# Where the third weighted burst of an attention turn stands on TensorE

## What was changed

The third burst (key tile 2) of a group goes from the end of its turn to the next turn, behind that turn's first transposed and plain scores and directly ahead of the fourth burst. It does so in the six turns of the loop; the last two groups keep their order. All waits stay as they are.

```diff
@@ -1451,15 +1451,17 @@
                     scores(i + 2, 3 * kt, 3 * kt + 1)
                     scores_t(i, kt, 1)
                     scores(i + 2, 3 * kt + 1, 3 * kt + 3)
-                    if kt >= 1:
+                    if kt in (1, 2):
                         weighted(i, kt - 1)
                     if kt == 0 and i >= 1:
+                        weighted(i - 1, QT - 2)
                         weighted(i - 1, QT - 1)
                     if kt == 1 and i >= 1:
                         o_transposes(i - 1)
             i = NG - 2
             scores_t(i, 0, 0)
             scores_t(i, 0, 1)
+            weighted(i - 1, QT - 2)
             weighted(i - 1, QT - 1)
             max_transposes(NG - 1)
             attn_transposes(0)
```

## The computation

```python
w = jnp.einsum('bhqd,bhkd->bhqk', q, k)
w = w / jnp.sqrt(jnp.float32(dh))
bias = jnp.tril(jnp.ones((T, T), dtype=w.dtype))
w = w * bias - NEG_BIG * (1.0 - bias)
w = jax.nn.softmax(w, axis=-1)
a = jnp.einsum('bhqk,bhkd->bhqd', w, v)
```

## Where the time went without the edit

| what | value |
|---|---|
| median of 3 runs | 178.13 us (178.12 to 179.08) |
| the profiled execution | 178.0 us, span 176.3 us |
| TensorE busy over the span | 157.8 us (89%) |
| VectorE, ScalarE, GpSimd busy | 133.6, 110.1, 90.6 us |
| one turn of the loop, 63.54 to 72.03 us | 8.49 us: TensorE 8.49, VectorE 7.62, ScalarE 6.06, GpSimd 3.82 us busy |
| granted TensorE clock in that turn | 1.00 |
| 87 to 97 us, behind the loop | TensorE 8.97, VectorE 5.32, ScalarE 7.73, GpSimd 5.38 us busy of 10.00 |

### Profiler output for the unedited kernel

The page is one execution under the profiler, slowest core; times in us unless marked ns, Lnnn a source line. Parts: engine busy times, 40 slices in busy tenths (PEclk is TensorE's granted clock), DMA queues, the critical chain, the costliest instruction groups (busy, mean ns, idle before and its releaser), DMA issues.

```text
span 176.3 us, 4438 instructions
## 1 busy us (share of the span) xinstructions
PE 157.8 (89%) x1432; PEld 87.2 (49%) x1434; DVE 133.6 (76%) x531; ACT 110.1 (62%) x218; POOL 90.6 (51%) x186
## 2 busy tenths in 40 slices
PE   6699798999999999999989889899988878999950
PEld 2275376633353544444452437677884635456530
DVE  1866589898989889898827549979878667999820
ACT  3163666295849495867686744366769775887620
POOL 7275052755354444444447522578845047777642
PEclk9999999999999999999999999999998899999995
DMA  4998472620414232300000059911101113331100
GB/s 121 254 282 281 113 191 83 217 56 18 124 47 96 55 81 65 75 2 2 6 2 0 4 176 408 379 50 65 61 30 33 60 30 93 91 103 41 45 22 13
DMA packets 12627, 17.06 MB, mean 97 GB/s; under 512 B 1858, under 2 KB 9924, under 8 KB 12604
## 3 DMA queue, kind: packets, MB, share of 16 engines
q1 hardware_dynamic: 11404, 14.82, 28.1%
q0 software_dynamic: 800, 1.84, 3.5%
q10 hardware_dynamic: 400, 0.12, 0.4%
HBM read 12.97 MB, written 3.80 MB: 95 GB/s over the span
## 4 chain that ended last, share of the span: by engine, by line
PE 73%; DVE 10%; issue 5%; ACT 4%; POOL 3%; DMA 2%; DVEq 1%; ACTq 0%; POOLq 0%
PE ps L1212 62%; DVE scored L840 4%; PE ps L1382 3%; PE ps L1541 2%; DMA x_sb<-in_x 2%; ACT probs L492 1%; POOL xp L733 1%; PE ps L1651 1%; PE ps L1340 1%; PE ps L1674 1%; PE ps L1224 1%; ACT xp_t L399 1%; ACT xn_t L399 1%; PE ps L1676 1%; PE ps L1437 1%
## 5 line engine op out<-in xcount | busy, mean ns | idle before, releaser
L840 DVE CUSTOM_DVE_ANT_0 scored<-ps,late_keys 128x512 bf16<-128x512 f32 (+3 forms) x128 | 55.4, 487 | 4.5 <-PE ps L1212 3.7
L492 ACT ACTIVATE probs<-ps 128x1024 f32<-128x1024 f32 (+3 forms) x64 | 42.2, 707 | 18.2 <-PE ps L1212 17.8
L1212 PE MATMUL ps<-qk_sb 72*128 72x384 bf16 (+7 forms) x256 | 46.9, 301 | 1.9 <-ACT probs L492 0.7
L713 POOL TENSOR_SCALAR_AFFINE_SELECT probs<-probs 128x256 f32<-128x256 f32 x64 | 25.8, 409 | 33.7 <-ACT probs L492 32.9
L1212 PEld LDWEIGHTS ps<-qk_sb 74*128 74x128 bf16 (+1 forms) x256 | 19.8, 98 | 25.1 <-ACT probs L492 8.5
L1212 PE MATMUL ps<-probs,vg 128*32 128x512 f32 (+3 forms) x256 | 23.9, 444 | 0.7 <-ACT o_sb L399 0.5
L749 POOL DMA_INDIRECT probs<-rows_dram,token_at x10 | 11.2, 1116 | 10.3 <-DVE token_at L1188 7.5
L1178 DVE COPY qk_sb<-qk_sb 128x704 f32 x26 | 13.2, 555 | 2.0 <-issue 1.9
L1212 PE MATMUL ps<-qk_sb,routed_t 128*32 128x352 f32 (+1 forms) x160 | 13.6, 460 | 0.4 <-ACT routed_t L399 0.2
L755 POOL DMA_INDIRECT out<-probs,token_at x10 | 10.7, 1075 | 5.7 <-DVE probs L1157 3.6
L733 POOL TENSOR_TENSOR xp<-xe,xs_sum 128x512 f32<-128x512 f32 (+1 forms) x8 | 8.2, 1024 | 7.7 <-DVE xs_sum L965 7.6
(11 more groups left out here) (192 smaller groups left out, 290.0 us busy)
## 6 DMA issues: line engine op xcount, KB each, us to landing
qk_sb<-in_gate_up SPq DMA_DIRECT2D x1, 2816.0 KB, 10.3
qk_sb<-q_parts_dram SPq DMA_DIRECT2D x21, 96.0 KB
qk_sb<-k_parts_dram SPq DMA_DIRECT2D x21, 96.0 KB
qk_sb<-in_down SPq DMA_DIRECT2D x1, 1536.0 KB, 13.7
k_parts_dram<-part SPq DMA_DIRECT2D x4, 256.0 KB, 2.6
rows_dram<-row SPq DMA_DIRECT2D x8, 128.0 KB
q_parts_dram<-part SPq DMA_DIRECT2D x6, 128.0 KB, 2.5
x_sb<-in_x SPq DMA_DIRECT2D x2, 256.0 KB, 4.6
```

The source lines that it names most:

```text
L492: nc.scalar.activation(probs[:, kt, 2 * pair:2 * pair + 2, kt * P:T], ps[:, bk:bk + 2, kt * P:T], ACT.Exp, scale=float(DH) ** -0.5).then_i ...
L713: nc.gpsimd.affine_select(out=blk, in_=blk, compare_op=ALU.is_ge, fill=0.0, base=0, pattern=[[0, 2], [1, P]], channel_multiplier=-1)\
L840: read = v.tensor_tensor_reduce(out=scored[:, u % 3, keys], in0=bank(unit_bank(i, u))[:, keys], in1=late_keys[:, T - w:T], scale=1.0, scal ...
L1212: return nc.tensor.matmul(o, lhs, rhs, start=start, stop=stop)
```

## Timing with the edit

New time over old: 0.9951, so close to no change.

| what | before | after |
|---|---|---|
| median | 178.23 us (177.26 to 181.07, 22 runs) | 177.56 us (176.71 to 180.42, 22 runs) |
| the profiled execution | 178.0 us, span 176.3 us | 177.68 us, span 175.9 us |
| TensorE busy over the span | 157.8 us | 155.7 us |
| one turn of the loop | 8.49 us | 8.51 to 8.52 us |
| first group's first burst to seventh group's first burst | 50.53 us | 49.95 us |

The ratio is 0.9951, with a 95% interval from 0.9931 to 0.9971: the kernel became faster by half a per cent. The ratio and its interval leave out the runs that took over 1.5% longer than the fastest of their kernel; the medians of the table hold all 22. The two profiled executions ran at a mean granted clock of 0.979 and 0.997, so that their busy times and spans do not differ by the change alone.

The account below looks back on a forecast made before the run. TensorE was taken to bound the loop at 8.49 us a turn, ScalarE the wait behind it. Gains of 0.3 us in six turns and 0.4 to 0.5 behind, in sum 0.7, took 178.13 to 177.4 us, range 176.6 to 178.4.

Parts of the forecast that it names:

- ScalarE ends the wait behind the loop; 0.4 to 0.5 us: Behind the loop: scores move up 0.57 us, so the next first burst's 0.52 us idle goes nearly whole, gaining 0.4 to 0.5.
- In six turns 0.3 us from the switch: In the loop: six joined pairs offer at most 0.9 us; after a wait, 0.05 us a turn remains, 0.3 in six.
- The switch was put at 0.15 us a turn: Between fp32 bursts and bf16 scores on TensorE: joining two bursts saves one burst's fixed part, about 0.15 us.
- The wait was put at 0.1 us: At a turn's end: plain scores ready at 77.74 need a PSUM bank VectorE reads until 77.80; with signal about 0.1 us.
- the start of the next scores: At a turn's end: transposed scores start at 77.26 instead of 77.83; plain scores two 0.24 us matmuls later, at 77.74.
- the exponentials that they wait for are just done: At a turn's end: two exponentials from 76.81, 0.36 us each, are just done when the next transposed scores start at 77.26.
- The wait for VectorE grows to 0.35 us a turn and makes the kernel slower: Strongest way to slower, in the loop: VectorE's nearly full queue costs 0.2 us in each of six turns, about 179.3 us.
- The total: Whole kernel: 178.13 less 0.7 is about 177.4 us; within 1% of before was given 0.87.

## Afterwards

### Why the prediction was right in its total, and where its parts were off

The measured cause of the gain is ScalarE's earlier start behind the loop. Once the third burst no longer stands ahead of the first scores after the loop, ScalarE waits 0.44 instead of 0.95 us for them, and its unbroken chain (two exponentials, the copy of the maxima, the copy of the accumulator) releases the next group's first burst 0.50 us sooner. With this one move alone the stretch from the first group's first burst to the seventh group's fell from 50.53 to 50.03 us; with the five moves inside the loop alone only to 50.46; with all six it is 49.95. From there the gain was carried unchanged for another 40.59 us of the kernel. With the two bursts set apart there by the maxima's transposes the stretch was 50.02 us, so the joining itself is not what counts at the exit. Inside the loop the joining saves 0.25 us a turn, and VectorE's read of the tenth plain-scores unit takes 0.27 us back.

- "ScalarE ends the wait behind the loop; 0.4 to 0.5 us": right, 0.50 measured. The move takes 0.57 us away from ahead of those scores; 0.07 comes back: without the burst the scores wait 0.17 us for the last key tile's exponential, less 0.10 from the switch that is saved. The idle time ahead of the first burst did not go nearly whole, as forecast, but from 0.52 to 0.23 us: the third burst now stands in that stretch and fills it. The time moved by ScalarE's chain, not by how much of the gap was left: with the bursts set apart no idle time was left, and the gain was the same.
- "In six turns 0.3 us from the switch": too much. The first turn gave 0.17 us, the next four gave back 0.02 each, together 0.08 us; the sixth pair stands behind the loop, and its share is in the 0.50 us. Two sizes in that sum were too small, the gain and the price, and the price by more.
  - The switch was put at 0.15 us a turn, from the fixed part of a burst. It is 0.25: the joined pair takes 0.79 us instead of 0.93, and the bf16 scores, now one run instead of two, save another 0.11 (2.40 us before; 2.56 less 0.27 of waits after). The Trainium skill, in "TensorEngine Tiling (Array Packing)", section "Key Properties", says that changing the tiling mode drains TensorE; the trace agrees with a cost on both sides of a burst, for the bursts write strips of 32 columns and the scores all 128. The data type is not what costs: between wide fp32 transposes and wide bf16 scores, before the change, lie 0.11 us (88.32 to 88.42), as between two of these transposes, while from wide bf16 scores of 512 columns to the bf16 transposes of the maxima, which write 8 columns, it is 0.32 us (80.145 to 80.465) instead of 0.22.
  - The wait was put at 0.1 us, for VectorE's read alone. Measured, TensorE stands 0.27 us, and by the trace VectorE's read asks for all of it. The step that failed is the start of the next scores: the forecast let them start at 77.26, where the third burst had started, and put two of them at 0.48 us. Without the switch ahead of that burst they could start at 77.17 (the matmul ahead starts at 77.11 and streams for 0.055 us), and two of them take 0.43 us, so that TensorE comes to the plain scores at 77.60. They can start at 77.87, 0.07 us behind the end of the read at 77.80, as after the change (78.49 to 78.56). The 0.10 us that the scores save on their side of the switch thus became waiting.
  - Inside the same time a second step failed, "the exponentials that they wait for are just done". The first of them did end at 77.19, but TensorE starts 0.14 us behind such an end (77.88 to 78.03 after the change), and in the new order only 0.56 us of matmuls lie between the last key tile's scores and the next turn's first ones (77.30 to 77.86), while the exponential of 0.384 us with its two hand-overs takes 0.73 (77.30 to 78.03). The wait is 0.17 us. In the loop it hides in VectorE's 0.27; behind the loop, where no plain scores follow, it counts in full. With VectorE's read of the tenth unit halved a turn took 8.41 us, which leaves the 0.17 us; with the exponential shortened by 0.11 us as well, 8.30, and the stretch behind the loop fell from 7.93 to 7.83 us.
- "The wait for VectorE grows to 0.35 us a turn and makes the kernel slower": the mechanism is the one that holds in the loop, the size was smaller. The wait is 0.27 us against 0.25 saved, which costs 0.02 us a turn and not 0.2, and the exit gave more.
- The total, 177.4 forecast and 177.56 measured, 0.7 and 0.67 us of gain: right, because 0.50 us at the exit carried it. That the two lie so close is in part luck: the trace accounts for 0.58 us, and the rest is within the measurement, whose interval runs from 0.3 to 0.7% of the time (0.5 to 1.2 us).

Open: the time of the whole kernel with the last move alone (178.41 beside 178.15 us, ratio 1.0001, 0.9964 to 1.0038) cannot confirm 0.5 us; only its trace does. The transposes that set the bursts apart have only 8 result columns; a run of wide matmuls between them was not tried. Nor was the exponential shortened by itself, with VectorE's read whole. It was not tried either whether some other work in the gap could keep the 0.25 us a turn.

### What to carry to other kernels

A burst that looks like a costly interruption of TensorE's queue can be the cover under which another engine finishes: before joining two bursts, take the cover's length (0.57 us here) from every hand-over behind it, with the producer's own duration and its signal counted from its input in the new order, and with the switch left out that the change removes. Waits that run side by side are not added: the one that ends last sets the price (here VectorE's read with 0.27 us, with ScalarE's 0.17 inside it). Where the loop is left and another engine becomes the bound, look at what stands ahead of that engine's input; moving 0.57 us of work from there gave 0.50 us once, more than five joined pairs together. When a part of the gain is smaller than the spread of whole times, measure between two landmarks inside the trace.

### What the runs showed of the hardware that was not expected

The distances between landmarks repeat to 0.01 us from kernel to kernel (40.59 us from the seventh first burst to the product shown above, in the profiles of all seven kernels), while the time behind them does not. In the routing stage, at 134 to 138 us, TensorE's granted clock differs from run to run. These are stretches of the profile before; columns: stretch, its us, busy us of TensorE, its weight loads, VectorE, ScalarE, GpSimd, granted clock, DMA.

```profile
128.00:134.00 6.00, 5.20 (x72) 4.79 (x72) 4.60 (x26) 4.19 (x13) 3.50 (x11) 1.00 0.14 46
134.00:138.00 4.00, 4.00 (x20) 2.11 (x19) 3.32 (x21) 3.67 (x7) 1.04 (x3) 0.61 0.19 66
```

and after:

```profile
128.00:134.00 6.00, 4.99 (x71) 4.64 (x72) 4.60 (x27) 4.21 (x13) 3.46 (x12) 1.00 0.14 46
134.00:138.00 4.00, 3.76 (x24) 2.46 (x25) 3.84 (x24) 3.91 (x9) 1.21 (x4) 1.00 0.20 66
```

A mean of 0.61 means that most of the stretch ran at the lower of the two levels, 1.2 GHz, after a stretch at 2.4 GHz with TensorE busy for 5.20 of 6.00 us. From the product at 130.57 (130.78) to the first expert product at 141.73 (141.37) the two executions take 11.16 and 10.59 us, a difference as large as the whole gain of this change. Nothing ties it to the change: a mean clock of at least 0.99 over the whole execution was seen in 10 of 22 runs after and in 10 of 23 of the kernel before, those taken beside the experiments. Among those runs the medians are 177.04 and 177.48 us.

In the loop, a bf16 matmul of 512 columns, with a weight load of its own, followed the one ahead after 0.215 us (78.03 to 78.24 after the change, at a granted clock of 1.00). The Trainium skill, in "TensorE: Matmul & The Clock Gate", section "Back-to-back issue gap", has two figures for this size: its formula for a matmul by itself comes to about 216 ns, and for a stream of weight loads and matmuls it says about 131 ns. The trace agrees with the first and not with the second; the measurement decides.
